# First layer's expert tiles scattered by token and mixed from plain loads, and all rows modulated behind attention

### What is the reference?

```python
# x: 32 batch rows x 64 tokens x 256; 2048 tokens in all; both layers choose 2 of 8 experts per token
out = attention(x, 16 heads, mask) @ Wo.T
xn  = out / rms(out) * rms_scale * (1 + sc[:, None, :]) + shift[:, None, :]   # sc, shift: one row per batch row
w, idx = softmax_of_top2(xn @ router_w.T)
y   = w2[e] @ gelu(w1[e] @ xn + b1[e]) + b2[e]                               # the two chosen experts e
x   = x + sum over the 2 chosen of w * y
gate = rmsnorm(x) @ wg_W + wg_b + cond @ gg_W + gg_b                         # second layer, again top 2 of 8
h   = mixture of three-layer ReLU experts W1, W2, W3 over x
x   = x + key_product_memory(rmsnorm(h))                                     # 8 heads, 16 of 4096 keys each
```

### What does the change do?

Values of a tile's two batch rows go into one PSUM bank and are copied with two instructions. No tile is modulated during attention: ScalarE scales all 16, GpSimd modulates 13, VectorE 3. The routing sums (token + 1), with 2048 added for the second choice, so that each slot knows which row of `rows_chosen` is its own; an empty slot points past its end and is dropped. GpSimd scatters each output tile there, in turn with the gathers, and eight plain loads of 512 KB bring the rows in token order. The conditioning part of the second gate is one product on VectorE and two matmuls, not 16 copies and 16 matmuls.

```diff
-MOD_FIRST, MOD_POOL = 8, 14
+MOD_POOL = 13
...
     def values(i):
         xg, tl = m.xt[(i // 4) % 2], (i % 4) * P
+        vb = projection_bank("v_copied", i + 1)
         for bb in range(2):
             t0 = tl + bb * SEQ
-            vb = projection_bank("v_copied", 2 * i + bb + 1)
             for par in range(2):
                 for k in range(KD):
-                    q = e.matmul(banks[par * SEQ:(par + 1) * SEQ, vb, 0:P], xg[:, k, t0:t0 + SEQ],
+                    q = e.matmul(banks[par * SEQ:(par + 1) * SEQ, vb, bb * P:(bb + 1) * P], xg[:, k, t0:t0 + SEQ],
                                  m.wv[:, k, par * P:(par + 1) * P], start=(k == 0), stop=(k == KD - 1))
-            q.then_inc(s["v_proj"], 1)
+        q.then_inc(s["v_proj"], 1)
...
+        for par in range(2):
+            half = slice(par * SEQ, (par + 1) * SEQ)
+            q = e.tensor_copy(m.vbd[i % 3][half, :, :, par * DH:(par + 1) * DH],
+                              banks[half, vb, 0:2 * P].rearrange("p (b h d) -> p b h d", b=2, h=8))
+        q.then_inc(s["v_copied"], 1)
...
-        if i == MOD_FIRST + 1:
-            e.wait_ge(s["squared"], MOD_FIRST)
-            scale_sums_dve(e, s, m.rms[:, 0:MOD_FIRST], m.ssq[:, 0:MOD_FIRST], 1e-6, own)
-        if i == MOD_FIRST + 2:
-            e.wait_ge(s["sqrt_done"], 1)
-            e.reciprocal(m.rms[:, 0:MOD_FIRST], m.rms[:, 0:MOD_FIRST]).then_inc(s["rms_ready"], 1)
...
 def modulation_pool(e, m, s, own):
...
-        if i < MOD_FIRST:
-            e.tensor_tensor(row[:, D:2 * D], row[:, D:2 * D], m.rms[:, i:i + 1].to_broadcast([P, D]), ALU.mult).then_inc(*own.up())
-            e.wait_ge(own.sem, own.n)
-        else:
-            e.wait_ge(s["att_scaled"], i - MOD_FIRST + 1)
+        e.wait_ge(s["att_scaled"], i + 1)
         e.tensor_tensor(at, at, row[:, D:2 * D], ALU.mult).then_inc(*own.up())
...
     e.wait_ge(s["inverse_summed"], r + 1)
-    e.tensor_copy(m.inverse[:, :], banks[:, 6, 0:GT]).then_inc(s["inverse_ready"], 1)
+    row, past, empty = (m.source[:, k, :] for k in range(3))
+    e.tensor_scalar(row, banks[:, 6, 0:GT], -1.0, None, ALU.add).then_inc(*own.up())
+    e.wait_ge(own.sem, own.n)
+    e.tensor_scalar(past, row, float(TOK), -float(TOK), ALU.is_ge, ALU.mult).then_inc(*own.up())
+    e.wait_ge(own.sem, own.n)
+    e.scalar_tensor_tensor(m.inverse[:, :], row, 0.0, past, ALU.max, ALU.add).then_inc(s["inverse_ready"], 1)
+    if r == 0:
+        e.tensor_scalar(empty, row, 0.0, m.beyond[:, 0:1], ALU.is_lt, ALU.mult).then_inc(*own.up())
+        e.wait_ge(own.sem, own.n)
+        e.tensor_tensor(m.place[:, :], empty, row, ALU.add).then_inc(s["places_ready"], 1)
...
+def scatter_pool(e, m, s, j):
+    e.wait_ge(s["ys_ready"], j + 1)
+    e.indirect_dma_start(m.rows_chosen[:, :], bass.IndirectOffsetOnAxis(ap=m.place[:, j:j + 1], axis=0), m.ys[j % 2][:, :], None,
+                         bounds_check=TOPK * TOK - 1, oob_is_err=False).then_inc(s[f"st_rows{j % 2}"], 16)
...
 def experts0_pool(e, m, s):
     e.wait_ge(s["ld_rows"], 16 * 4)
     e.wait_ge(s["inverse_ready"], 1)
+    for j in range(3):
+        fetch_pool(e, m, s, j, "x_turned", 0)
+    e.wait_ge(s["places_ready"], 1)
     for j in range(GT):
-        fetch_pool(e, m, s, j, "x_turned", 0)
+        if j + 3 < GT:
+            fetch_pool(e, m, s, j + 3, "x_turned", 0)
+        scatter_pool(e, m, s, j)
...
-        store_ys_sp(e, m, s, j - 1, "ys_ready")
...
     for i in range(NT):
-        mix_landed(e, s, i, 0, 0)
-        e.scalar_tensor_tensor(m.x_sb[:, i, :], m.mixb[(2 * i) % 8], m.gate[:, i, 0:1], m.x_sb[:, i, :], ALU.mult, ALU.add
+        if i % 4 == 0:
+            e.wait_ge(s[f"ld_chosen{i // 4}"], 32)
+        e.scalar_tensor_tensor(m.x_sb[:, i, :], m.mix0[i // 4][0][:, i % 4, :], m.gate[:, i, 0:1], m.x_sb[:, i, :], ALU.mult, ALU.add
                                ).then_inc(*own.up())
...
 def mix0_sp(e, m, s, io):
+    for n in range(2):
+        e.wait_ge(s[f"st_rows{n}"], 16 * YS_STORES[n])
+    for q in range(4):
+        for k in range(TOPK):
+            o = k * TOK + q * 512
+            e.dma_start(m.mix0[q][k], m.rows_chosen[o:o + 512, :].rearrange("(n p) d -> p n d", p=P)
+                        ).then_inc(s[f"ld_chosen{q}"], 16)
     e.wait_ge(s["y_done"], GT)
     for x in range(GT // NT, NE):
         load_last1(e, m, s, io, x)
...
+    for half in range(2):
+        q = e.matmul(banks[half * SEQ:(half + 1) * SEQ, 5, 0:NT * NE], m.ones[0:COND + 2, 0:SEQ], m.condx[:, half, :],
+                     start=True, stop=True)
+    q.then_inc(s["gate_soft"], 1)
...
-            store_rows_sp(e, m, s, m.att, "att_modulated", 0, range(0, MOD_FIRST, 4))
...
             for x in range(NE - NA, NE):
                 load_last0(e, m, s, io, x)
-            store_rows_sp(e, m, s, m.att, "att_modulated", 0, (MOD_FIRST,))
+            store_rows_sp(e, m, s, m.att, "att_modulated", 0, range(0, NT - 4, 4))
             e.wait_ge(s["last_modulated"], 1)
             store_rows_sp(e, m, s, m.att, "att_modulated", MOD_POOL - NT, (NT - 4,))
             experts0_sp(e, m, s, io)
```

More of the change, by code:

```diff
@@ L103, in memory @@
     m.iotap = sb("iotap", [P, P])
-    m.token_t = sb("token_t", [P, NT])
+    m.token_t = sb("token_t", [P, TOPK, NT])
     m.token_p = sb("token_p", [P, 1])
+    m.beyond = sb("beyond", [P, 1])
     m.inverse = sb("inverse", [P, GT], U32)
+    m.place = sb("place", [P, GT], U32)
     m.rows_in = nc.dram_tensor("rows_in", [TOK, D], F32, kind="Internal").ap()
+    m.rows_chosen = nc.dram_tensor("rows_chosen", [TOPK * TOK, D], F32, kind="Internal").ap()
     m.rows_out = nc.dram_tensor("rows_out", [GT * P, D], F32, kind="Internal").ap()
@@ L168, in memory @@
     m.pts = carve(8, P)
-    m.vbd = [[carve(8, 2 * DH) for _ in range(2)] for _ in range(3)]
+    m.vbd = [carve(2, 8, 2 * DH) for _ in range(3)]
     m.ots = carve(KD, P)
@@ L197, in memory @@
     m.first1 = [m.weights[:, x * REG:x * REG + 3072] for x in range(NE - 4, NE)]
-    m.mixb = [m.hs[n // 4][:, (n % 4) * D:(n % 4 + 1) * D] for n in range(8)]
+    m.source = m.te[:, :, :].rearrange("p g e -> p (g e)")[:, 0:3 * GT].rearrange("p (k g) -> p k g", k=3)
+    m.mix0 = [[m.weights[:, q * REG + k * 1024:q * REG + (k + 1) * 1024].rearrange("p (n d) -> p n d", d=D) for k in range(TOPK)]
+              for q in range(4)]
     carve = carver(0)
@@ L257 @@
 wo_turned wo_copied router_done router_copied
-score_ready summed counted placed rows_ready inverse_summed slots_ready tiles_ready inverse_ready gate_diff gate_exp gate_ready
+score_ready summed counted placed rows_ready inverse_summed places_ready slots_ready tiles_ready inverse_ready gate_diff gate_exp gate_ready
 ld_first0 ld_first1 ld_first2 ld_second0 ld_second1 ld_second2 ld_second3
-ld_xg0 ld_xg1 ld_xg2 st_ys0 st_ys1
+ld_xg0 ld_xg1 ld_xg2 st_rows0 st_rows1 ld_chosen0 ld_chosen1 ld_chosen2 ld_chosen3 st_ys0 st_ys1
 x_turned xgt_copied h_done bcol_ready h_gelu y_done ys_ready
@@ L288, in constants_pool @@
     e.iota(m.iotap[:, :], [[1, P]], base=0, channel_multiplier=0, allow_small_or_imprecise_dtypes=True)
-    e.iota(m.token_t[:, :], [[P, NT]], base=0, channel_multiplier=0, allow_small_or_imprecise_dtypes=True)
-    e.iota(m.token_p[:, :], [[0, 1]], base=0, channel_multiplier=1, allow_small_or_imprecise_dtypes=True)
+    e.iota(m.token_t[:, :, :], [[TOK, TOPK], [P, NT]], base=0, channel_multiplier=0, allow_small_or_imprecise_dtypes=True)
+    e.iota(m.beyond[:, :], [[0, 1]], base=4 * TOK, channel_multiplier=1, allow_small_or_imprecise_dtypes=True)
+    e.iota(m.token_p[:, :], [[0, 1]], base=1, channel_multiplier=1, allow_small_or_imprecise_dtypes=True)
     e.iota(m.iota8[:, :, :], [[0, NT], [1, NE]], base=0, channel_multiplier=0, allow_small_or_imprecise_dtypes=True)
@@ L300, in constants_pool @@
                     base=DH - 1, pattern=[[DH, 8]], channel_multiplier=-1).then_inc(s["hmask_ready"], 1)
-    for vs in m.vbd:
-        for v in vs:
-            e.memset(v, 0.0).then_inc(s["vbd_zero"], 1)
+    for v in m.vbd:
+        e.memset(v, 0.0).then_inc(s["vbd_zero"], 1)
 def load_last0(e, m, s, io, x):
@@ L353 @@
 PROJ = (4, 7)
-MOD_FIRST, MOD_POOL = 8, 14
+MOD_POOL = 13
 def attention_sp(e, m, s, io):
     for g in range(2, NG):
-        e.wait_ge(s["v_proj"], 2 * (4 * (g - 2) + 3) + 2)
+        e.wait_ge(s["v_proj"], 4 * (g - 2) + 4)
         e.dma_start(m.xt[g % 2][:, :, :], io["xT"][:, g * 512:(g + 1) * 512].rearrange("(c p) t -> p c t", p=P)
@@ L435, in weigh_values @@
         e.wait_ge(s["pts_copied"], i + 1)
-        e.wait_ge(s["v_copied"], 2 * i + 2)
+        e.wait_ge(s["v_copied"], i + 1)
         if i > 0:
@@ L441, in weigh_values @@
                 r, c = 32 * (hp % 4), (hp // 4) * P
-                q = e.matmul(banks[r:r + 32, B_O, c + bb * SEQ:c + (bb + 1) * SEQ], m.vbd[i % 3][bb][:, hp, :],
+                q = e.matmul(banks[r:r + 32, B_O, c + bb * SEQ:c + (bb + 1) * SEQ], m.vbd[i % 3][:, bb, hp, :],
```

(107 more changed lines are left out.)

### What did one profiled run look like?

How to read it: one execution, slowest core, us unless ns; L and a number is a source line. 1 busy time by engine, 2 the same in 40 slices (tenths; PEclk the granted TensorE clock), 3 DMA queues, 4 the chain that set the end, 5 groups by cost and what they waited for, 6 DMA issues and landing times.

```text
span 1782.0 us, 44129 instructions
## 1 busy us (share of the span) xinstructions
PE 1544.8 (87%) x15790; PEld 1374.7 (77%) x15790; DVE 1140.8 (64%) x5077; ACT 990.2 (56%) x3405; POOL 237.2 (13%) x283
## 2 busy tenths in 40 slices
PE   7876399999963899998965599999999999999989
PEld 3543299999953899998844498888888888888888
DVE  5997511111126233332276999999999999999985
ACT  4886233333322111111167688898888889888873
POOL 1004211111042111111060000000000000000000
PEclk9998599999975899999987799999999999999999
DMA  7500555555555577778280000000000000000000
GB/s 218 121 2 25 201 178 178 189 181 179 182 168 182 182 250 250 251 255 293 98 275 1 1 2 5 5 5 5 5 2 5 5 5 5 5 5 5 2 5 11
DMA packets 93486, 175.68 MB, mean 99 GB/s; under 512 B 8437, under 2 KB 44117, under 8 KB 92886
## 3 DMA queue, kind: packets, MB, share of 16 engines
q1 hardware_dynamic: 85684, 154.05, 26.1%
q0 software_dynamic: 6816, 18.62, 3.4%
q10 hardware_dynamic: 770, 0.18, 0.1%
HBM read 156.25 MB, written 16.58 MB: 97 GB/s over the span
## 4 chain that ended last, share of the span: by engine, by line
PE 45%; DVE 37%; ACT 9%; issue 4%; DMA 3%; POOL 2%; ACTq 0%; DVEq 0%; POOLq 0%
PE banks L1221 12%; PE banks L968 8%; PE banks L952 8%; DVE att L1858 5%; ACT tokens L1807 4%; ACT weights L1807 4%; PE banks L1246 4%; DVE hs L1610 4%; DVE att L1852 3%; PE banks L1743 3%; DVE hs L1605 2%; DVE weights L1867 2%; DVE weights L1651 2%; DVE weights L543 2%; PE banks L421 2%
## 5 line engine op out<-in xcount | busy, mean ns | idle before, releaser
L1743 PE MATMUL banks<-weights 128*128 128x256 f32 x1024 | 253.9, 393 | 12.2 <-DVE weights L1867 12.2
L1717 PEld LDWEIGHTS banks<-weights 128*128 128x128 f32 x2048 | 251.5, 195 | 5.9
L1717 PE MATMUL banks<-weights 128*128 128x128 f32 x2048 | 253.1, 278 | 0.0
L1771 PEld LDWEIGHTS banks<-att 128*128 128x128 bf16 x6144 | 211.6, 101 | 35.8 <-DVE att L1858 17.8
L1771 PE MATMUL banks<-att 128*128 128x32 bf16 x6144 | 217.2, 197 | 13.3 <-DVE att L1858 12.9
L1743 PEld LDWEIGHTS banks<-weights 128*128 128x128 f32 x1024 | 187.5, 193 | 34.9 <-DVE weights L1867 14.0
L1307 ACT ACTIVATE ht<-banks,bcol 128x128 f32<-128x128 f32 x156 | 44.5, 368 | 271.3 <-PE banks L1221 271.3
L1020 ACT ACTIVATE ht<-banks,bcol 128x128 f32<-128x128 f32 x312 | 88.8, 368 | 185.4 <-PE banks L968 185.4
L1807 ACT ACTIVATE weights<-iotap,xg 128x128 bf16<-128x128 bf16 x505 | 150.9, 392 | 13.8 <-DVE xg L1693 13.8
L1807 ACT ACTIVATE weights<-iotap,iotag 128x128 bf16<-128x128 bf16 x484 | 144.8, 391 | 15.3 <-DVE iotag L1693 14.8
L1807 ACT ACTIVATE tokens<-iotap,xg 128x128 bf16<-128x128 bf16 x505 | 150.8, 391 | 0.0
(11 more groups left out here) (266 smaller groups left out, 2484.9 us busy)
## 6 DMA issues: line engine op xcount, KB each, us to landing
weights<-in_w1T SPq DMA_DIRECT2D x39, 1024.0 KB, 5.0
weights<-in_W SPq DMA_DIRECT2D x39, 1024.0 KB, 6.4
weights<-in_W SPq DMA_DIRECT2D x47, 512.0 KB, 3.5
rows_out<-ys SPq DMA_DIRECT2D x78, 128.0 KB, 1.7
weights<-in_w2T SPq DMA_DIRECT2D x8, 1024.0 KB, 10.4
weights<-mod_table SPq DMA_DIRECT2D x8, 512.0 KB, 11.6
weights<-in_downT SPq DMA_DIRECT2D x4, 1024.0 KB, 7.0
weights<-in_up SPq DMA_DIRECT2D x4, 1024.0 KB, 9.5
```

The source lines that it names most:

```text
L1717: x = e.matmul(banks[:, b, h * P:(h + 1) * P], m.downT[:, c, (CQ * q + h) * P:(CQ * q + h + 1) * P], m.xnT[:, c, i * P:(i + 1) * P], start ...
L1743: x = e.matmul(banks[:, B_OUT + i % 2, 0:D], m.hid[:, c, i % 2 * P:(i % 2 + 1) * P], m.up[:, c, :], start=(c == 0), stop=(c == NC - 1))
L1771: x = e.matmul(banks[:, B_G + n, t * NC:(t + 1) * NC], m.lo[n][:, t, :], m.hw[n][:, part].rearrange("p (g c t) -> p g c t", c=NC, t=SET)[: ...
```

### How fast was the old version?

| | before |
|---|---|
| median of 3 runs | 1782.7 us |
| profiled execution, own time | 1783.29 us |
| its span | 1782.0 us |
| busy: PE, DVE, ACT, POOL | 1544.8, 1140.8, 990.2, 237.2 us |
| mean granted TensorE clock | 0.933 of full speed |
| DMA in the first expert stage (40 slices) | 168 to 201 GB/s |

### Faster or slower?

Run time went down by 0.85%.

| | before | after |
|---|---|---|
| median | 1783.17 us (12 runs) | 1767.26 us (12 runs, 1765.1 to 1776.84) |
| ratio to before, 95% interval | | 0.9915 (0.9901 to 0.9929) |
| profiled execution, own time; span | 1783.29; 1782.0 us | 1767.18; 1765.9 us |
| busy PE, DVE, ACT, POOL | 1544.8, 1140.8, 990.2, 237.2 us | 1531.1, 1138.3, 988.6, 237.8 us |

The account below looks back on a forecast made before the run. The prediction took VectorE to set the pace in attention. It summed 8 us from attention and 16 us from between the layers, gating included, to 24 us, giving 1758 us, range 1747 to 1770.

Parts of the forecast that it names:

- The stretch between the layers: From the last expert output to the last mixed tile squared: ends near 531 instead of 548.04 us, 16 us net.
- VectorE's multiply-adds: Between the layers, 32 multiply-adds at 0.49 us take 16 us if loads keep up.
- loads that lag: Between the layers, about 2 us taken off the 17 us gain for late plain loads.
- the gating: Second gate: taking conditioning out of it gives 1 us.
- The values: In attention, two copies of about 0.42 us per turn replace four of 286 ns: 0.3 us a turn, 4 us over 14.
- VectorE sets the pace: In attention, VectorE's work was said to set the length of each turn, 8.89 us at first, 11.10 us with GpSimd modulating.
- The modulation move: GpSimd out of attention's last six turns: about 2 us each for three of them, 6 to 7 us gained.
- The price of GpSimd beside the routing: Behind attention, 13 tiles modulated on GpSimd, about 23 us, slow VectorE's routing by perhaps 2 us.
- the third tile: Behind attention, VectorE modulates a third tile, costing 1 us.
- 8 us in front of the first experts: Attention ends about 11 us earlier; after losses in the routing and late last store, 8 us remain.
- The scatters: In the expert stage, scatters have a slot of some 7 us per tile and should stay hidden.
- The way to the other side: Scatters delay gathers about 1 us on each of 39 tiles, late weights eat attention's gain: near 1798 us; slower 0.05.

### Why was the prediction right in direction and too large?

**The main cause.** The gain comes from the stretch between the two expert stages alone: with the scatter, the plain loads and the new gating, and attention as before, the kernel took 1767.1 us (0.991 of before), as fast as the whole change at 1767.3. Two slow rounds lay over each other there, and the change takes both away. GpSimd's 32 gathers brought a tile in about 2.7 us (16 tiles in 42.5 us). Behind them, ScalarE and TensorE took turns at each tile, 2.17 us a round where tiles were at hand, since TensorE began each tile with a matmul whose input ScalarE copied after finishing the tile before. The whole change with only the old gating put back took 1782.8 us, and the kernel before with only the new gating took 1783.6, neither clear of the 1783 before (0.9992 to 1.0019 and 0.9974 to 1.0004 of it). The scatter and the plain loads were not tried apart. From the last expert output to the second routing these two take 49.3 and 50.7 us, the kernel before 51.4, and the whole change 32.7.

**The stretch between the layers: about the right sum, partly for the wrong reason.** The prediction let the last tile be squared near 531 us, 17 us sooner, with VectorE's multiply-adds or the loads as the new pace, took off 2 us for loads that lag, and gave 1 us to the gating. The first rows were mixed at 514.7, as forecast, and the last tile was squared at 533.0 and reached TensorE at 533.3. The scatter landed 2.1 us after its issue, and while only the loads were on the queue (511 to 517 us) they ran at 345 GB/s, where 250 had been assumed; behind the first rows VectorE didn't wait for them again. But the pace is TensorE's, 1.17 us a tile at a granted clock of 0.50 (1.2 GHz), where VectorE needs 0.9. The gating was mis-sized most: it is worth 15.5 us beside plain loads (1782.8 against 1767.3) and nothing without them. Counting it as 1 us came from reading it on a chain where the gathers hid it. That the 16 us came out all the same is luck: the forecast passed over the round of ScalarE and TensorE, and by its sum the change without the new gating would have kept 15 us of them, where it kept none.

**The values: 4 us forecast, none measured.** With this part alone the kernel took 1783.6 us (1.0018 of before, interval 1.0005 to 1.003). The step that failed was "VectorE sets the pace". A turn of attention is one round through VectorE and TensorE, 8.88 us with and without the wide copies. The copies are done while VectorE would wait for TensorE's scores. From 60 to 120 us VectorE was busy 57.8 of 60 us, but the copies, which it made in that wait, were not on the round.

**The modulation move: 6 to 7 us gained in attention, 3 lost behind it, was the forecast.** Moved alone, it made attention end 7.2 us earlier in its trace (4.5 in the trace of the whole change) and the routing 6.7 us longer, and the kernel took 1785.2 us (1.0013 of before). The price of GpSimd beside the routing was forecast at 2 us plus 1 for the third tile, so the step that failed here is the size of that term: 3 us forecast, 6.7 measured. With GpSimd's 13 tiles left out (one addition kept) and all else as in the change, that routing took 23.5 us in place of 31.8, and the kernel 1762.7 us in its single run: the 8.3 us between them are VectorE's operations waiting beside GpSimd's. In the kernel before, with six tiles on GpSimd there, it took 25.2. An operation of a tile's modulation on VectorE took 0.37 us alone and 0.72 to 0.85 beside GpSimd (2.15 and 2.55 for three). The Trainium skill, in "SBUF — State Buffer", section "SBUF: two separate sides", says that VectorE and GpSimd share a pair of SBUF ports as an exclusive lock, held among others by operations of VectorE with two SBUF inputs against a GpSimd operation that reads SBUF, and that whichever comes second is blocked for the whole instruction. The trace agrees: the two-input operations above took about twice as long, while the maximum and index searches, with one input, took 1.18 and 2.19 us with GpSimd busy and without.

**A lead in the second experts that isn't the change's.** From the start of the second experts on, the lead grew from 14.7 us (568.17 against 582.88) to 17.9 at their last output (866.07 against 883.96); 16.1 were left at the end. TensorE's granted clock rose earlier into that stage: it was 0.73 in 570 to 575 us and 1.00 from 575 on, 7 us into it, where before it was 0.65 in 590 to 595 and 1.00 from 595 on, 12 us into it. In both TensorE had been mostly idle in the routing ahead. But with the modulation moved alone, which gains nothing between the layers, the stage began near 583.8 and the clock was 1.00 from 590 on, so this differs between executions and can't be put down to the change.

**The end.** Sum forecast: 8 us in front of the first experts and 16 between the layers, 1758 us. Measured: nothing in front (the first gather came 2.2 us later), 18.6 us in the trace from the last expert output to the second routing, and 15.9 us in all, 1767.3, near the top of the range of 1747 to 1770. The 8 us in front are what is missing. The scatters did stay hidden in the expert stage: from the first transposes to the last output's addition it took 286.6 us, before 286.2. The way to the other side, 39 us of delayed gathers, didn't come; its 1798 us still counted the 8 us in front that it gave up, and without them its own terms give 1806.

### What carries over to other kernels?

Before taking away the wait that ends last in a stretch, look at the round that runs behind it: here a loop of two engines at 2.17 us a tile stood just below gathers at 2.7, so that either change alone gave nothing and both gave 16 us. An engine at 96% is not what sets the pace unless the work to be cut is on the round itself; walk one turn of the chain and see whether the instruction is in it. Elementwise work on GpSimd that is moved off one busy stretch of VectorE should not land beside another that has no slack.

### What did the runs show of the hardware?

- Attention with the same code ended at 184.43, 186.62 and 187.53 us in three kernels that differ only behind it. TensorE's granted clock fell in different places of the last turns, to 0.66 over 150 to 160 us in one and 0.84 in another. A gain of 2 us in such a stretch can't be read from one trace.
- Eight loads of 512 KB in rows of 1 KB moved 345 GB/s while nothing else was on the queue (511 to 517 us), well over the 250 that was assumed, and a scatter of 128 rows of 1 KB, with rows past the end dropped, landed 2.1 us after its issue.
- The first gather of the second expert stage took 5.7 us before and 6.5 after, while expert weights filled the queues (387 and 382 GB/s); the first stage's took 2.9 beside 45 and 57 GB/s.
- A short copy on VectorE, 0.17 us elsewhere, took 0.59 when it started under a GpSimd addition of 128x256, and ended 0.04 us behind it (seen once alone; beside all of GpSimd's modulation such copies took 0.58 to 0.62).
